# Four blocks of 64 tokens behind the self-attention, three of them beside the recurrence's steps

## The edit

Behind the self-attention the 512 tokens of a core are regrouped by a DMA into four blocks of 128 rows: 64 tokens of both batch elements each (`xs`). Cross-attention, MLP, second cross-attention and drive are done block by block (`b_...` tasks). Block s of the drive releases a preload of its own PSUM tile, and the scan's 64 steps of that block. The whole, the steps, their silus and layer 3 included, is now one plan in one order. The cross-attention of all four blocks, and everything of block 0, precede the switch of ScalarE's table to Silu. For blocks 1 to 3 the MLP, norms, queries, output and drive are issued as single matmuls (split into 32 weight columns, as the pieces before), which the scheduler puts beside the steps; scores, turned scores and weighing stay whole. The exponential of their second cross-attention is made from tanh: exp(x) = 2 / (1 + tanh(-x / 2)) - 1, on ScalarE and three VectorE instructions.

```diff
+BLOCKS = 4
+BT = TOKENS // BLOCKS
+STEPS = TOKENS - 1
...
-        x = soft(SA, p, *norm("sa_n", p, x))
-        x = soft(CA, p, *norm("ca_n", p, x))
+        moved.append(work.add("sync", "move", None, 0, p, 0.3, x, ("tensor", "out", A1, 0, BATCH - 1 - p), lag=2.5))
+        sa_outputs += soft(SA, p, norm("sa_n", p, x)[0])
...
-        x = mlp("swiglu", p, *norm("mlp_n", p, x))
-        x = soft(MH, p, *norm("lnq", p, x))
-        h, bias = norm("lnu", p, x)
-        u = work.add("tensor", "drive", None, 0, p, 0.9, h, composed, fills=[(("u", p), 1, ("scalar", "drive", None, 0, p))])
-        work.add("scalar", "drive", None, 0, p, 0.5, u)
...
+    def gated(s, h):
+        used = []
+        for m in range(MT // 2):
...
+            if s:
+                f = None
+                ahead = ("scalar", "silu_table", None, 0, 0) if s > 1 else ("tensor", "b_scores_t", MH, -1, 0)
+                for piece in range(8):
+                    f = work.add("tensor", "b_hidden", "swiglu", (m, piece), s, 0.25, *([f] if f else [h, ahead]), fills=() if f else fills)
+                for i in range(2):
+                    f = work.add("scalar", "b_hidden", "swiglu", (m, i), s, 0.33, f, old, ("scalar", "silu_table", None, 0, 0))
+                used.append(work.add("vector", "b_hidden", "swiglu", m, s, 0.45, f))
...
+        if s:
+            y = work.pieces("b_down", "swiglu", s, 0.45, MT, *used, fills=fills)
+        else:
+            y = work.add("tensor", "b_down", "swiglu", -1, s, 3.6, *used, fills=fills)
...
+    for s in range(BLOCKS):
+        x = block_out(SA, s, None, *sa_outputs)
+        x = cross(s, block_norm("ca_n", s, x)[0])
+        x = gated(s, block_norm("mlp_n", s, x)[0])
+        x = mixed(s, *block_norm("lnq", s, x))
+        h, biased[s] = block_norm("lnu", s, x)
+        fills = [(("u", s), 1, ("vector" if s else "scalar", "b_drive", None, 0, s))]
+        u = work.pieces("b_drive", None, s, 0.25, KT, h, composed, fills=fills)
+        u = work.add("vector" if s else "scalar", "b_drive", None, 0, s, 0.35, u)
+        work.add("tensor", "preload", None, s, 0, 0.25, u, None if s else ("vector", "means", None, 0, 0),
+                 fills=[(("z", s), 1, ("scalar", "silu", None, min(BT * (s + 1), STEPS) - 1, 0))])
...
+    work.add("scalar", "silu_table", None, 0, 0, 0.2, *[("scalar", "b_exps", CA, i, s) for i in range(2) for s in range(BLOCKS)],
+             *[("scalar", "b_exps", MH, i, 0) for i in range(2)])
...
+    for n in range(1, STEPS):
+        s, first = divmod(n, BT)
+        g = work.add("tensor", "step", None, n, 0, 0.1, g, None if first else ("tensor", "preload", None, s, 0), lag=-0.05)
+        g = work.add("scalar", "silu", None, n, 0, 0.17, g)
...
+                    def b_powers(a, part, s):
...
+                        eng.tensor_scalar(e, e, 1.0, None, ALU.add).then_inc(*powers.next((part, s, "sum")))
+                        eng.wait_ge(*powers.at((part, s, "sum")))
+                        eng.reciprocal(e, e).then_inc(*powers.next((part, s, "inverse")))
+                        eng.wait_ge(*powers.at((part, s, "inverse")))
+                        eng.tensor_scalar(e, e, 2.0, -1.0, ALU.mult, ALU.add).then_inc(*powers.next((part, s)))
...
+                    def step(_, n, p):
+                        if n in PLAN.beside:
...
+                            by_columns(psum[:, bank, 0:columns], beside[:, 0:P], beside[:, 0:columns], True, True)
+                        eng.wait_ge(*g_done.at(n))
+                        by_columns(zs[n // BT][0:STATE, n, :], a_pad[:, 0:STATE], G[:, :, n], False, True).then_inc(*z_ready.next(n))
```

More of the change, by code:

```diff
@@ L57 @@
[L57 to L61, removed]
@@ L68 @@
[L68 to L77, removed]
+    "clock lag None": -1.42, "clock load x": -3.13, "clock weights a1": -4.38, "clock weights a2": -1.21,
@@ L159, in __init__, with pieces @@
         self.us, self.after, self.fills, self.lag, self.later = {}, {}, {}, {}, {}
+        self.beside = {}
     def add(self, engine, kind, what, part, p, us, *after, fills=(), lag=0.0):
         task = (engine, kind, what, part, p)
-        us = max(us - self.trim.get(engine, 0.0), 0.1) if us else us
+        us = max(us - self.trim.get(engine, 0.0), 0.1) if us and kind not in ("step", "silu") else us
         self.us[task], self.after[task], self.fills[task] = us, [t for t in after if t], fills
-        self.lag[task] = DRAIN if engine == "tensor" else lag
+        self.lag[task] = lag if kind == "step" else DRAIN if engine == "tensor" else lag
+        return task
+    def pieces(self, kind, what, p, us, count, *after, fills=()):
+        task = None
+        for piece in range(count):
+            task = self.add("tensor", kind, what, piece, p, us, *(after if task is None else [task]), fills=fills if task is None else ())
         return task
@@ L236, in order @@
                 bank, last, count, begin = filled[t]
-                if count:
+                if t[1] == "step":
+                    scanning = t[3] < STEPS - 1
+                    if count:
+                        self.beside[t[3]] = bank, last, count
+                elif count:
                     self.idle[t] = bank, last, count
@@ L247, in order @@
             order[t[0]].append(t[1:])
+            if t[1] in ("step", "silu"):
+                passed[t[0]] = end[t]
             for f in followers[t]:
@@ L255, in order, with following @@
         return order
+    def following(self, ready, free, soonest):
+        for t in ready:
+            if t[1] in ("step", "silu") and t[3]:
+                when = max(free[t[0]], soonest[t])
+                if t[1] == "step":
+                    return {"tensor": (when, 0.1), "scalar": (when + 0.1 - 0.05 + HOP, 0.17)}
+                return {"scalar": (when, 0.17), "tensor": (when + 0.17 + HOP, 0.1)}
+        return {}
     def fillers(self, t, begin, start):
@@ L350, in quantised, with soft @@
         return out(a, p, bias, *o)
[L353 to L361, removed]
+    def soft(a, p, hT):
+        q = project(a, p, hT, "scalar", "queries", 1.25)
+        k = project(a, p, hT, "scalar", "keys", 1.5)
+        v = project(a, p, hT, "scalar", "values", 0.9)
         weighed, o = {}, []
@@ new lines, in plan @@
+    start, ended = ("scalar", "silu", None, 0, 0), g
+    m3 = work.pieces("compose3", None, 0, 0.25, KT * KT, start, fills=[(("m3",), 1, ("vector", "m3", None, 0, 0))])
+    m3 = work.add("vector", "m3", None, 0, 0, 0.45, m3)
+    ready3 = []
+    for b in range(BATCH):
+        kv = work.pieces("kv", None, b, 0.23, 2 * KT * KT, start, fills=[(("kv", b), 1, ("vector", "kv", None, 0, b))])
+        ready3.append(work.add("vector", "kv", None, 0, b, 1.2, kv))
+    turned, biased3 = {}, {}
+    for s in range(BLOCKS):
+        t = work.pieces("turn3", None, s, 0.27, KT, biased[s], start, fills=[(("t3", s), 1, ("vector", "turn3", None, 0, s))])
+        biased3[s] = work.add("pool", "bias3", None, 0, s, 0.8, t)
+        turned[s] = work.add("vector", "turn3", None, 0, s, 0.45, t)
@@ new lines, in plan @@
+    state, q = {}, None
+    for s in range(BLOCKS):
+        last = ("scalar", "silu", None, min(BT * (s + 1) - 2, STEPS - 1), 0)
+        state[s] = work.add("pool" if s < BLOCKS - 1 else "vector", "state", None, s, 0, 0.5 if s < BLOCKS - 1 else 0.27, last,
+                            ("vector", "means", None, 0, 0))
+    for s in range(BLOCKS):
+        for piece in range(KT * KT):
+            q = work.add("tensor", "residual3", None, (s, piece), 0, 0.25, turned[s], q, ("tensor", "preload", None, BLOCKS - 1, 0),
+                         fills=[] if q else [(("q3", ft), 1, ("scalar", "queries3", None, (1, ft), 0)) for ft in range(KT)])
@@ L492 @@
+            m = work.add("vector", "centre3", None, tt, b, 0.42, m)
+            m = work.add("vector", "finish3", None, tt, b, 0.42, m, r)
+            work.add("sync", "store", None, tt, b, 0.1, m)
+    return work
+UNITS3 = [(ft, i) for ft in range(KT) for i in range(2)]
+PLAN = plan()
+PLAN.later = LATER
+ORDER = PLAN.order()
 FF1, FF2 = 4096, 8192
@@ L1120, in scores_t @@
                         ready(keys[1])
-                        def rows(j, weights, moving, start, stop):
+                        for j in range(2):
                             for i in range(2):
@@ new lines, in whole, with pieces_of, h_of, b_norm @@
+                    def whole(out, weights, moving, start, stop):
+                        return eng.matmul(out, weights, moving, start=start, stop=stop, skip_group_check=True)
+                    def pieces_of(piece, count):
+                        return (whole, range(count)) if piece < 0 else (by_columns, [piece])
+                    def h_of(name, s):
+                        return hT_ready if not s or name == "ca_n" else hT_ready_v, (name, "b", s)
+                    def b_norm(name, piece, s):
+                        key = (name, "b", s)
+                        product, parts = pieces_of(piece, KT)
```

(125 more changed lines are left out.)

1234 lines of the change are left out of this document (774 added, 460 removed).

## The computation

```python
# layer 0: quantised self-attention a1, quantised cross-attention a2, GEGLU MLP
# layer 1
h = x + attention(rmsnorm(x), rmsnorm(x), sa)               # self-attention SA, 16 heads
h = h + attention(rmsnorm(h), context, ca)                  # cross-attention CA, 77 keys
h = h + (silu(hn @ w_gate) * (hn @ w_up)) @ w_down          # MLP "swiglu", 256 -> 1024, hn = rmsnorm(h)
# layer 2
x = h + mha(layernorm(h), layernorm(context))               # second cross-attention MH, 8 heads
U = (layernorm(x) @ W_in.T + b_in) @ Bmat                   # the drive, 64 wide
def step(s, u_t):
    s = silu(s @ A.T) + u_t                                 # one step for each of the 256 tokens
    return (s, s)
states = scan(step, 0, U)
x = x + states @ Cmat + mod                                 # mod: one row for each batch element
# layer 3: attention over the context, softmax over the queries, then a layer norm
```

## The kernel as it stood

| | |
|---|---|
| time, median of 3 runs | 496.91 us (496.37 to 498.3) |
| profiled execution: its span (slowest core) | 497.6 us |
| cores, span | 485.7 to 497.6 us |
| busy, share of the span | PE 87%, PEld 60%, DVE 46%, ACT 43%, POOL 15% |
| chain that ended last | PE 59%, DVE 19%, issue 12%, ACT 5% |

### Its profile

One profiled execution on the slowest core, in us unless ns is written; L12 is line 12 of the kernel. 1 busy time (PEld: TensorE's weight loads), 2 busy tenths in 40 slices (PEclk: granted clock), 3 DMA queues, 4 the chain that ended last, 5 costly groups with the idle time before them and its releaser, 6 DMA issues.

```text
span 497.6 us, 13238 instructions; the slowest of 8 cores (485.7 to 497.6 us)
## 1 busy us (share of the span) xinstructions
PE 434.6 (87%) x5756; PEld 296.4 (60%) x5756; DVE 229.5 (46%) x517; ACT 211.5 (43%) x672; POOL 73.5 (15%) x112
## 2 busy tenths in 40 slices
PE   0989577578999999898899998799899999999995
PEld 0867355456788876655678886557744444444543
DVE  0599988988741364656764343841000000000535
ACT  1377735445642409475543104143233333333760
POOL 4533223334410000000000021221000000000001
PEclk9997757878999999999999999999999999999857
DMA  6999300000000000000000000000000000000001
GB/s 169 321 338 317 100 0 1 2 0 1 1 1 1 1 1 0 1 2 3 1 0 2 1 0 1 1 3 5 4 4 3 4 3 3 4 3 3 2 0 44
DMA packets 4058, 16.81 MB, mean 34 GB/s; under 512 B 902, under 2 KB 2336, under 8 KB 2976
## 3 DMA queue, kind: packets, MB, share of 16 engines
q1 hardware_dynamic: 3856, 14.91, 9.2%
q10 hardware_dynamic: 144, 1.05, 0.7%
HBM read 15.43 MB, written 0.52 MB: 32 GB/s over the span
## 4 chain that ended last, share of the span: by engine, by line
PE 59%; DVE 19%; issue 12%; ACT 5%; POOL 2%; DMA 1%; SPq 1%; DVEq 0%; POOLq 0%
PE psum L1280 26%; PE psum L1015 5%; PE psum L1203 4%; PE psum L1024 3%; DVE nmax L1556 3%; PE psum L1216 3%; PE psum L1127 3%; PE psum L813 3%; PE psum L1102 2%; PE psum L1179 2%; DVE turned_late L1666 2%; PE psum L1090 2%; PE psum L1407 1%; DMA a_pad<-in_AT 1%; PE psum L1396 1%
## 5 line engine op out<-in xcount | busy, mean ns | idle before, releaser
L1280 PE MATMUL psum<-w_l 128*32 128x192 f32 (+2 forms) x2040 | 119.7, 311 | 1.2 <-issue 1.2
L2018 ACT ACTIVATE scanned<-psum 64x2 f32<-64x2 f32 x255 | 42.6, 167 | 88.3 <-PE psum L1280 86.9
L1280 PEld LDWEIGHTS psum<-scanned,a_pad 128*32 128x32 f32 x1016 | 37.0, 108 | 62.9 <-ACT scanned L2018 59.5
L1280 PE MATMUL psum<-scanned,a_pad 128*32 128x2 f32 x1016 | 59.0, 181 | 0.5 <-issue 0.4
L1203 PE MATMUL psum<-hT,w_l 128*128 128x256 f32 x256 | 58.5, 382 | 0.0
L1203 PEld LDWEIGHTS psum<-hT,w_l 128*128 128x128 f32 x256 | 47.1, 190 | 8.8 <-issue 2.2
L1280 PEld LDWEIGHTS psum<-w_l 128*32 128x32 f32 x2040 | 49.9, 110 | 2.1 <-issue 2.0
L1739 DVE TENSOR_TENSOR state<-scanned 128x256 f32<-128x256 f32 x1 | 0.4, 426 | 107.4 <-ACT scanned L2018 107.4
L1102 PE MATMUL psum<-ident,work 128*128 128x128 f32 (+1 forms) x192 | 31.2, 320 | 13.8 <-DVE work L1656 5.5
L903 POOL TENSOR_TENSOR rstd<-ms,half 128x2 f32<-128x2 f32 (+1 forms) x18 | 12.7, 709 | 189.5 <-DVE ms L1469 108.1
L1935 ACT ACTIVATE work<-psum,nbias,qs 128x256 f32<-128x256 f32 x64 | 35.2, 575 | 12.1 <-DVE nbias L1559 12.1
(11 more groups left out here) (195 smaller groups left out, 658.7 us busy)
## 6 DMA issues: line engine op xcount, KB each, us to landing
w_l<-in_w_l SPq DMA_DIRECT2D x2, 3072.0 KB, 27.0
w_l<-in_w_l SPq DMA_DIRECT2D x4, 1024.0 KB, 18.7
w_l<-in_w_l ACTq DMA_DIRECT2D x1, 1024.0 KB, 8.0
w<-in_w_l SPq DMA_DIRECT2D x1, 1024.0 KB, 38.1
rows<-in_rows SPq DMA_DIRECT2D x1, 768.0 KB, 7.8
x_res<-in_x SPq DMA_DIRECT2D x2, 256.0 KB, 8.8
out<-work SPq DMA_DIRECT2D x4, 128.0 KB, 1.9
rows<-in_rows SPq DMA_DIRECT2D x1, 384.0 KB, 38.3
```

The source lines that it names most:

```text
L1280: mm = eng.matmul(out[cut], weights[:, cut], moving, start=start, stop=stop, skip_group_check=True)
L2018: eng.activation(G[0:STATE, :, n + 1], z[0:STATE, n, :], ACT.Silu) \
```

## On the chip

The edit saved 4.2% of the run time.

The changed kernel takes 474.41 us (median of 4 runs, 473.57 to 475.02), the kernel before 497.61 us beside it (median of 4 runs, 496.37 to 529.16). The ratio, which leaves out executions in which the cores of one die were slow, such as the one of 529.16 us, is 0.9579, with a 95% interval from 0.9483 to 0.9676: faster by 3.2 to 5.2%. The profiled execution has a span of 471.6 us on its slowest core, core 4; the cores span 461.1 to 471.6 us.

The account below looks back on a forecast made before the run. TensorE was taken to bound the kernel up to 329 us, then a chain of 254 steps, then layer 3. 496.9 - 31 + 21 - 2 = 485, put at 483 us for overlapping charges, between 467 and 496.

Parts of the forecast that it names:

- The scan is a chain whose gaps are free: Scan, 329 to 459.5 us: 254 dependent steps of 0.51 us; work in TensorE's gaps nearly free if no piece outlasts its gap.
- The start 31 us earlier: Ahead of the scan: about 47 us of work removed, 16 us charged back, so the scan starts near 298 us.
- 47 us removed: Ahead of the scan: 32 us of MLP, 13 of second cross-attention and a little drive no longer precede it.
- 16 charged for block 0's own chain: Ahead of the scan: block 0 runs alone from cross-attention to drive, a latency chain only partly filled by other blocks' work.
- Inside the scan I add 21 us: Scan: 21 us added to 130, for undivided groups, pieces that hardly fit a gap, and waiting at the first block boundary.
- the nine undivided groups: Scan: scores, turned scores and weighing, 0.9 to 1.5 us each, add about 10 us.
- The second-layer pieces and ScalarE's pieces: Scan: 24 second-layer pieces with 256 moving columns and some 48 ScalarE pieces hardly fit a gap and add 6 us.
- The wait at the first block boundary: Scan: 5 us of waiting, because block 1's chain is longer than the 32 us of 64 steps.
- Layer 3 gains 2 us: Layer 3, behind the scan: 2 us shorter, as queries of three blocks are ready.
- The strongest way to end slower: Scan: blocks 1, 2 and 3 each miss their boundary by some 12 us, idle TensorE loses full clock: 505 us.

## Review

### Why the prediction was right, and where a term was not

The main cause of the measured outcome is the overlap. On a core at full clock the scan's first silu comes at 295.75 us instead of 327.6 (-31.8), because three quarters of the MLP, of the second cross-attention and of the drive no longer stand whole ahead of it; the scan pays 9.7 us for what is now beside its steps (127.8 to 137.5 us); layer 3 is the same (30.4 and 29.9 us). The sum is -22.6 us there, and 497.61 to 474.41 us on the slowest cores, which carry 8 to 10 us more in either kernel: half clock in layer 3 before, a granted clock of 0.81 ahead of 190 us after. With the same blocks but nothing of layers 1 and 2 beside the steps the kernel took 545.23 us, its first silu came at 379 us or later, and its scan took 127 us: in that form the blocks by themselves do not gain, the overlap does. That run was scheduled anew and kept the single matmuls, so it is no exact price of the overlap, and a better order of blocks without overlap was not tried.

**The scan is a chain whose gaps are free.** Right. A step takes 0.50 us with idle columns, with a piece of 128 columns, or with 0.28 us of MLP on ScalarE in it. With the MLP's pieces cut to 32 columns the scan was not shorter (138.8 to 142.6 us against 138.1 to 140.4), but its clock had fallen to half in part of it, so that run alone proves nothing. 99 of the 254 gaps have no piece at all.

**The start 31 us earlier: 47 us removed, 16 charged for block 0's own chain.** Measured 31.8 us, so the difference was right. No run measures the 47 and the 16 apart, so how well each was put is not shown, and what stood behind the charge was only half seen. Between the load of the Silu table and the first silu, 21 us, TensorE does 17.3 us of pieces of other blocks (core 0 of the changed kernel, 274.9 to 295.75 us):

```profile
L1462 PE MATMUL psum<-w_l 128*32 128x128 f32 (+1 forms) x500 | 17.3, 287 | 0.0
```

In TensorE's order these are the whole MLP of block 1, as forecast, and also 27 of 32 first-layer pieces of block 2. So much of the "removed" work is still ahead of the scan. It is mostly filling: with those pieces cut to 32 columns the stretch was 17.3 to 17.6 us on seven of eight cores instead of 20.6 to 21.7, so about 4 us of the start is TensorE's work and the rest is in the main block 0 waiting for one engine after the other.

**Inside the scan I add 21 us.** This is the step that failed, by its size: 9.7 us was measured. Of its three parts, the nine undivided groups (scores, turned scores and weighing of blocks 1 to 3) were put at 10 us (0.9 to 1.5 us each) and cost 6.75 (0.28 to 1.18 each). The second-layer pieces and ScalarE's pieces were put at 6 and cost under 1 (0 to 0.06 us a step; 16 of the 24 second-layer pieces are in the scan, block 1's eight come ahead of it). The wait at the first block boundary was put at 5, and the step there was 0.37 us too long. It is 0.36 to 0.37 us on every core of two profiles, which looks like the length of what stands in front of it and not like a wait: block 1's MLP was already done when the scan began.

What was missed is 4 us at steps where no group stands. The largest, step 35, is 1.23 us on core 0. The first row below is core 0, the next two are core 6, and the last is core 0 of the kernel before, in its scan:

```profile
315.44 0.23 PE L1462 MATMUL psum<-w_l 128*32 128x32 f32 x4 [1.16 <-issue]
```

```profile
314.72 0.95 DVE L2162 RECIPROCAL w_l<-w_l 77x128 f32<-77x128 f32 x1
314.96 0.23 PE L1462 MATMUL psum<-w_l 128*32 128x32 f32 x4 [0.42 <-issue]
```

```profile
342.57 0.26 PE L1280 MATMUL psum<-w_l 128*32 128x64 f32 x4 [0.29 <-issue]
```

TensorE stops here at the same place on all eight cores, and on the eight of a second profile of the same kernel, for steps 0.49 to 1.51 us too long. The rows that start again are idle columns, in front of which the kernel waits for nothing, and the profile names no releaser. It is not a wait for VectorE: on core 0 TensorE starts again as a reciprocal ends, but on core 6 in the middle of one, and the kernel before has such holes too (0.45 us at its step 30) while VectorE is idle. What holds TensorE there stays open.

**The length of a group is what it costs the step behind it.** Shown for one: with the weighing of block 3 in four parts and all pieces behind it three steps later, its hole fell from 0.97 to 0.33 us and the 64 steps around it went from between 34.2 and 34.6 us down to 33.5 us on the two cores that kept full clock; on the six others the clock fell and the 64 steps took 34.0 to 35.5 us. With four groups divided but the pieces behind them left in place the scan grew by 5 us: at one place TensorE waited 1.00 us for VectorE with a step behind it, as the scores' maxima were not ready, and at half clock behind that the steps took 0.7 to 0.9 us. A hole at one of the nine groups is not always the group's length alone: at the scores of block 1 it is 0.34 to 0.92 us from core to core. The Trainium skill, "TensorE: Matmul & The Clock Gate", "Part 2: What happens when you issue a matmul", says that matmuls stay in program order and only weight loads are pulled ahead; the trace agrees, as the step 1.00 us long held up depended on nothing in the waiting piece.

**Layer 3 gains 2 us.** It gained 0.5 us. The slowest core shows 8.8 us less there, but that is the clock: core 2 of the kernel before was at 0.50 from 470 to 480 us, as was core 5, and the six others at 1.00.

**The strongest way to end slower**, missed boundaries and a lost clock, did not come: the clock in the scan is 1.00 on seven cores and 0.99 on core 3. Both of its ingredients can be had: holes of 1.2 to 1.65 us and a clock of 0.58 over 4 us appeared as soon as groups were divided without moving what follows. Its 505 us does not follow from its own terms, though: three misses of 12 us in place of the 5 charged give 483 + 31 = 514, before any loss of clock.

The time, 474.41 us, is 8.6 us under the 483 forecast and inside 467 to 496; the scan's term alone was 11 us too high. Part of that is luck. The sum started from a slowest core that lost 8 us to half clock in layer 3. The slowest core of the changed kernel does not lose them there, but 10 us ahead of the scan at a granted clock of 0.81, which stood in no term; a core without that ends at 461 to 464 us.

A choice of the change that the trace bears out: the exponential of blocks 1 to 3 by tanh needs no switch of ScalarE's table. Core 0 loads a table at 274.90 us, for the silus, and then none until layer 3, at 434.89 us. One load takes 1.28 us in this trace; the Trainium skill, "ScalarE: Activation LUTs", section "What ACT_TABLE_LOAD costs", states about 1283 ns for it, and the trace agrees.

What stays open: why two or four cores, always neighbours in pairs, were some 10 us later than the others in all nine executions of the changed kernel. In the two that were profiled these are the cores granted 0.81 (core 4 from 140 to 180 us, where core 0 had 1.00); in the others only their mean clock, 0.90 to 0.92, points to it. Of eight executions of the kernel before whose cores are on record, one has such a pair. Whether the change brings it about is not shown. What holds TensorE at the steps without a group is open too.

### What to carry to other kernels

A chain of tiny dependent steps leaves TensorE room: cut the work ahead of it along the axis of the chain, start the chain with the first block, and put the rest beside the steps in pieces no longer than a gap. Price each undivided group in front of a step at what it outlasts the gap by (0.3 to 1.2 us here), and pieces that fit at nothing. On an engine that keeps its order, a piece must also be ready when its turn comes: when one is made later, move what depends on it too. Refilling the gaps left empty should keep the clock up; that was not run.

### What the runs showed of the hardware that was not expected

- TensorE's clock is not safe inside a busy chain. With idle columns left out at a handful of steps (one group divided), six of eight cores fell to a mean of 0.77 to 0.88 over 26 steps; core 3 had 0.71 over 8 us, with TensorE busy 7.0 of 8 us by the profile. Pieces of 32 instead of 128 columns brought 0.50 to 0.71 over 20 us on all cores (core 3: busy 16.8 of 20). In the changed kernel's scan the clock stayed at 1.00, which is 2.4 GHz, on seven cores; half of that is 1.2 GHz.
- What half clock costs a step depends on what stands beside it. With idle columns of 192 beside it (behind the divided groups, 376 to 379 us, core 7) a step takes 0.75 us instead of 0.50, at a granted clock of 0.50. With pieces of 32 columns it takes 0.54 us at the same granted clock (308 to 324 us, core 2). So it is mainly the filling that stretches a step at half clock, as it then outlasts its gap.
- A third level of the clock, 0.81, was granted to cores 4 and 5 from 140 to 180 us while the two other cores of their die had 1.00 with the same work. These two ended at 471 to 472 us, at a mean clock of 0.91 to 0.92, and the six others at 461 to 464 us, at 0.94 to 0.96.
- TensorE can stop for 0.2 to 1.5 us inside the scan where the kernel waits for nothing: in two profiles of the changed kernel at the same instruction on all cores, for different times.
